# A graph layer with eight experts: first layer in 16-bit halves, column bounds by sums of magnitudes, and a third output buffer for the experts

**Trace summary.** The page is one execution under the profiler, slowest core; times in us unless marked ns, Lnnn a source line. Parts: engine busy times, 40 slices in busy tenths (PEclk is TensorE's granted clock), DMA queues, the critical chain, the costliest instruction groups (busy, mean ns, idle before and its releaser), DMA issues.

```text
span 659.8 us, 10249 instructions
## 1 busy us (share of the span) xinstructions
PE 565.7 (86%) x3671; PEld 438.5 (66%) x3672; DVE 412.6 (63%) x777; ACT 298.3 (45%) x569; POOL 251.4 (38%) x215
## 2 busy tenths in 40 slices
PE   2598989999999999999999999706999899999900
PEld 1486878756657666666766665705889788889800
DVE  5655866777468769876974321886566575554542
ACT  0264646524242233224222203356676676767662
POOL 4242312303043007003300610206477778787663
PEclk9999989999899999999999999856999999999965
DMA  9361300020021111220211223796588989999894
GB/s 239 71 167 36 118 0 1 6 70 0 2 64 48 49 49 48 62 79 3 81 60 49 62 80 117 260 305 193 117 183 168 190 187 194 187 205 196 176 175 64
DMA packets 41441, 71.87 MB, mean 109 GB/s; under 512 B 11084, under 2 KB 15316, under 8 KB 41000
## 3 DMA queue, kind: packets, MB, share of 16 engines
q0 software_dynamic: 12864, 29.74, 22.8%
q1 hardware_dynamic: 27009, 36.81, 19.4%
q10 hardware_dynamic: 1518, 4.66, 2.5%
HBM read 46.07 MB, written 26.17 MB: 109 GB/s over the span
## 4 chain that ended last, share of the span: by engine, by line
PE 59%; DMA 14%; ACT 7%; DVE 7%; POOL 6%; issue 5%; SPq 1%; ACTq 1%; POOLq 0%; DVEq 0%
PE psum L1302 26%; PE psum L1286 9%; DMA out_x<-y,target_i 7%; PE psum L1222 7%; PE psum L1339 7%; POOL out_x L580 4%; PE psum L1433 3%; DMA Wg_sb<-in_L_ffn_Wg 3%; PE psum L1444 3%; POOL xg L573 2%; DMA x_in<-in_x 2%; DVE stat L817 1%; ACT y L780 1%; ACT h L657 1%; PE psum L1410 1%
## 5 line engine op out<-in xcount | busy, mean ns | idle before, releaser
L965 DVE TENSOR_TENSOR hot_key<-iota_key,key_w 128x1200 f16<-128x1200 f16 x125 | 115.5, 924 | 67.7 <-PE psum L1286 66.9
L639 ACT ACTIVATE counts<-psum 128x400 bf16<-128x400 f32 x125 | 61.6, 507 | 152.2 <-PE psum L1286 151.9
L580 POOL DMA_INDIRECT out_x<-y,target_i x54 | 90.4, 1673 | 37.3 <-ACT y L780 13.4
L1302 PE MATMUL psum<-counts,z_hi 125*128 125x500 bf16 x400 | 102.2, 376 | 2.2 <-ACT h L657 1.6
L1302 PE MATMUL psum<-counts,z_lo 125*128 125x500 bf16 x400 | 101.5, 376 | 0.0
L547 POOL TENSOR_TENSOR h_lo<-h,h_hi 128x500 fp32r<-128x500 f32 x16 | 23.5, 1499 | 167.9 <-ACT h_hi L664 167.9
L965 DVE TENSOR_TENSOR hot_lo<-iota_lo,lo_w 128x768 f16<-128x768 f16 x125 | 83.6, 668 | 0.0
L1286 PE MATMUL psum<-hot_key,hot_lo 128*128 128x200 f16 x750 | 81.8, 249 | 0.7 <-ACT counts L639 0.7
L1286 PEld LDWEIGHTS psum<-hot_key,hot_lo 128*128 128x128 f16 x750 | 66.1, 98 | 21.5 <-ACT counts L639 0.9
L1222 PE MATMUL psum<-W_sb,xT 128*125 128x256 f32 (+1 forms) x320 | 76.1, 392 | 0.0
L573 POOL DMA_INDIRECT xg<-xt_d,token_i x56 | 58.4, 1042 | 39.7 <-DVE token_i L1122 23.0
(11 more groups left out here) (229 smaller groups left out, 1062.0 us busy)
## 6 DMA issues: line engine op xcount, KB each, us to landing
w_raw<-in_L_ffn_W SPq DMA_DIRECT2D x16, 512.0 KB, 6.3
b_now<-in_L_ffn_b SPq DMA_DIRECT2D x27, 256.0 KB
x_res<-in_x SPq DMA_DIRECT2D x20, 224.0 KB
out_x<-x SPq DMA_DIRECT2D x20, 224.0 KB
xt_d<-xt SPq DMA_DIRECT2D x20, 224.0 KB
x_in<-in_x SPq DMA_DIRECT2D x2, 1120.0 KB
x_in<-in_x ACTq DMA_DIRECT2D x1, 1120.0 KB
W_sb<-in_L_gnn_W ACTq DMA_DIRECT2D x1, 1024.0 KB, 8.0
```

The source lines that it names most:

```text
L580: pool.indirect_dma_start(out=out[:, :], in_=y[:, k % 2, i], in_offset=None, out_offset=bass.IndirectOffsetOnAxis(ap=target_i[:, 2 * k + i ...
L639: act.activation(counts[:, it % 2, :, place:place + W], psum[:, WIN + w % 2, 0:MW].rearrange("p (w h) -> p h w", w=W), ACT.Copy).then_inc( ...
L965: ins = dve.tensor_tensor(hot[:, w % RING].rearrange("p s (n two) -> p s n two", two=2), iota[:].rearrange("p (o n two) -> p o n two", o=1 ...
L1302: ins = mm(psum[:, AGG + c, 0:GN], half[:, t, c * 128:(c + 1) * 128], counts[0:P, g % 2, t], start=(t == 0 and n == 0), stop=(t == T - 1 a ...
```

**Old kernel.**

- time, median of 3: 665.39 us
- profiled execution: time, span: 661.56 us, 659.8 us
- busy in the span: PE, PEld: 565.7, 438.5 us
- busy in the span: DVE, ACT, POOL: 412.6, 298.3, 251.4 us
- PE busy in 420 to 460 us: 15.95 us
- PE busy in 520 to 560 us: 38.14 us
- PE busy in 600 to 660 us: 25.57 us

**Reference program.**

```python
# x: 2500 x 512; src, dst: 80000 edges, sorted by dst; 8 experts of 512 -> 256 -> 512, two per row
h = layernorm(x)
h = h + segment_sum(h[src], dst)               # sum over neighbours
x = x + relu(h @ gW1 + gb1) @ gW2 + gb2
t = layernorm(x)
gate = softmax(t @ Wg); topv, topi = top_k(gate, 2); topv /= topv.sum() + 1e-6
for e in range(8):
    out += (gelu(t @ eW1[e] + eb1[e]) @ eW2[e] + eb2[e]) * score[:, e:e + 1]
x = x + out
```

**Patch.** The first layer multiplies 16-bit halves: rows and weights are each split in a high and a low half, and three products (high by high, high by low, low by high) are summed. VectorE writes the low half of the transposed rows (low_columns). The column bound of gW1 comes from a sum of magnitudes, taken on TensorE over 16-bit magnitudes, in place of a maximum. The gate columns are scaled too. Wg, gW1 and gb2 are loaded so that one partition reads one contiguous piece. The rows come in six batches, and the flag is computed ahead of the fifth batch. In the hand-over the last five normalisations go to ScalarE, and the split of the weights of experts 3 and 4 comes later. In the expert stage y has three buffers, the first block is turned from the gathered rows themselves, and the adds of a block wait for the two blocks before it only as far as expert changes ask.

```diff
-BATCHES = ((0, 2), (2, 5), (5, 10), (10, 15), (15, 20))
+YB = 3
+PAD = 2 * YB * 128
+BATCHES = ((0, 1), (1, 3), (3, 6), (6, 10), (10, 15), (15, 20))
...
+            sp.dma_start(Wg_sb[:], Wg.rearrange("(p k) e -> p k e", k=KC)).then_inc(S["wg_in"], 16)
             for cut in CUTS:
                 sp.dma_start(dst_i[cut], dst.rearrange("(p e) -> p e", p=P)[cut]).then_inc(S["dst_in"], 16)
-            sp.dma_start(Wg_sb[:], Wg.rearrange("(k p) e -> p k e", p=128)).then_inc(S["wg_in"], 16)
...
             def let_add(k):
-                if k == 3:
+                if k == YB + 1:
                     sp.wait_ge(S["waits_known"], 1)
-                if k >= 2:
-                    sp.wait_ge(y_out[k % 2], 32 * (k // 2))
-                if k in (1, 2):
-                    sp.wait_ge(y_out[(k - 1) % 2], 32)
-                elif k >= 3:
-                    landed = sp.value_load(landed_i[0:1, k:k + 1], min_val=32, max_val=32 * NB)
-                    sp.wait_ge(y_out[(k - 1) % 2], landed)
+                landed = {back: sp.value_load(landed_i[0:1, back - 1, k:k + 1], min_val=32, max_val=32 * NB)
+                          for back in (1, 2) if k - back >= YB}
+                for back in (1, 2):
+                    if k >= back:
+                        sp.wait_ge(y_out[(k - back) % YB], landed[back] if back in landed else 32)
                 sp.sem_inc(S["rows_free"], 1)
...
-                if k + XB + 1 <= NB:
+                if k + XB + 1 < NB:
                     gather(k + XB + 1)
...
-                act.activation(xT[:, t % 2], psum[:, SM + t % 2, 0:KC * P], ACT.Copy).then_inc(S["xn_T_ready"], 1)
+                act.activation(xT_top[:, t % 2], psum[:, SM + t % 2, 0:KC * P], ACT.Copy).then_inc(S["xn_T_ready"], 1)
...
             std2(G - 2, 3)
-            split_high(0)
+            split_high_up(0)
             std2(G - 1, 0)
+            norm2(G - 2, 3)
...
-
-            split_high(3)
-            split_high(4)
 
             act.wait_ge(S["at_tile_ready"], 1)
             act.activation(token_part[:, :, 0], at_tile[:], ACT.Copy, scale=iota_p[:]).then_inc(S["parts_ready"], 1)
+            split_high(3)
...
+            def low_columns(t):
+                dve.wait_ge(S["xn_T_ready"], t + 1)
+                if t >= 2:
+                    dve.wait_ge(S["z_done"], t - 1)
+                dve.tensor_tensor(xT_rest[:, t % 2], psum[:, SM + t % 2, 0:KC * P], xT_top[:, t % 2], ALU.subtract).then_inc(S["xn_low_ready"], 1)
...
+            low_columns(6)
             close_rows()
-            statistics(3)
             dve.wait_ge(S["flaws_done"], 1)
             dve.tensor_scalar(flag_i[:], psum[0:1, WIN, 510:511], 1.0, None, ALU.min).then_inc(S["range_ready"], 2)
...
             def first_layer(t):
...
-                for b, columns in enumerate(HALVES):
+                trio = ((xT_top, W1_hi), (xT_top, W1_lo), (xT_rest, W1_hi))
+                for n, (x_, w_) in enumerate(trio):
+                    if n == 1 and t == 0:
+                        pe.wait_ge(S["first_lo_ready"], KC)
+                    if n == 1 and 1 <= t < T - 1:
+                        turn_normal(t + 1)
+                    if n == 2:
+                        pe.wait_ge(S["xn_low_ready"], t + 1)
                     for k in range(KC):
-                        ins = mm(psum[0:P, AGG + 2 * (t % 2) + b, 0:columns.stop - columns.start], xT[:, t % 2, k * P:(k + 1) * P],
-                                 W1_sb[:, k, columns], start=(k == 0), stop=(k == KC - 1))
+                        for b, columns in enumerate(HALVES):
+                            ins = mm(psum[0:P, AGG + 2 * (t % 2) + b, 0:columns.stop - columns.start], x_[:, t % 2, k * P:(k + 1) * P],
+                                     w_[:, k, columns], start=(n == 0 and k == 0), stop=(n == 2 and k == KC - 1))
                 ins.then_inc(S["z_done"], 1)
```

More of the change, by code:

```diff
@@ L60 @@
 FAR, PAST = -1.0e4, 6.0e4
+MID = N // 2
 EPS = 1e-5
 ROUND = 12582912.0
-EXPONENT, MAGNITUDE = 255 << 23, (1 << 31) - 1
-LEAST, MOST_W = 2.0 ** -100, 2.0 ** 100
+EXPONENT = 255 << 23
+LEAST = 2.0 ** -100
 def gnn_moe(nc, x, src, dst, gW1, gb1, gW2, gb2, Wg, eW1, eb1, eW2, eb2, out):
@@ L88, in gnn_moe @@
         ones = keep("ones", [128, 1], F32)
+        part16 = keep("part16", [128, 1], BF16)
+        one16 = keep("one16", [128, 1], F16)
+        least16 = keep("least16", [1, D], BF16)
         flag_i = keep("flag_i", [1, 1], I32)
@@ L142, in gnn_moe @@
         first_use = ExitStack()
-        W1_size = allocator(first_use)("W1_size", [128, KC, D], F32)
+        W1_raw = allocator(first_use)("W1_raw", [128, KC, D], F32)
         first_use.close()
         W2_raw = sb("W2_raw", [128, KC, D], F32)
[L146 to L149, removed]
+        W1_hi, W1_lo = (sb(n, [128, KC, DE], F16) for n in ("W1_hi", "W1_lo"))
+        w1_inverse = sb("w1_inverse", [128, D], F32)
         second_use = ExitStack()
@@ L153, in gnn_moe @@
         xn = sb("xn", [P, 3, D], F32)
-        xT = sb("xT", [128, 2, KC * P], F32)
+        xT_top, xT_rest = (sb(n, [128, 2, KC * P], F16) for n in ("xT_top", "xT_rest"))
+        abs_use = ExitStack()
+        W1_abs = allocator(abs_use)("W1_abs", [128, KC, D], BF16)
+        abs_use.close()
         z = sb("z", [P, ZF, D], F32)
+        Wg_abs = sb("Wg_abs", [128, KC, NE], F32)
+        Wg_up = sb("Wg_up", [128, KC, NE], F32)
+        gate_inverse = sb("gate_inverse", [128, NE], F32)
         stat1 = sb("stat1", [P, T, 6], F32)
@@ L172, in gnn_moe @@
         hit = sb("hit", [NW, 2, NCH], F32)
+        mid_lo = sb("mid_lo", [NW, 2], F32)
         chunk_up = sb("chunk_up", [NW, NCH], F32)
+        third_use = ExitStack()
+        wide = allocator(third_use)("wide", [P, NCH], F16)
+        third_use.close()
         chunk_down = sb("chunk_down", [NW, NCH], F32)
@@ L303, in gnn_moe @@
         x_tiles = x.rearrange("(p t) d -> p t d", t=T)
-        x_in_sems = [S["x_in_" + c] for c in "abcde"]
+        x_in_sems = [S["x_in_" + c] for c in "abcdef"]
         res_in = [S["res_in_" + c] for c in "abcd"]
@@ L308, in gnn_moe @@
         ew_in = [S[f"ew_in_{e}"] for e in range(NE)]
-        y_out = [S["y_out_a"], S["y_out_b"]]
+        y_out = [S["y_out_" + c] for c in "abc"]
         b2_in = [S["b2_in_a"], S["b2_in_b"]]
@@ L352, in _ @@
                   .then_inc(S["next_in"], 16)
-            for col, row in ((b1_col, gb1), (b2_col, gb2)):
-                sp.dma_start(col[:], row.rearrange("(k p) -> p k", p=128), allow_slow_non_contiguous=True).then_inc(S["small_in"], 16)
-            sp.dma_start(b2_row[:], gb2.rearrange("(o n) -> o n", o=1).broadcast_to([P, D])).then_inc(S["small_in"], 16)
             sp.wait_ge(S["xn_ready"], HALF)
-            load_rows(sp, 3)
+            load_rows(sp, 4)
             sp.wait_ge(S["range_ready"], 2)
@@ L433, in _ @@
             sp.wait_ge(S["agg_done"], G)
-            for e in range(3):
+            for e in range(4):
                 load_expert(e)
@@ L477, in _ @@
                 let_add(k)
-            for b in range(2):
-                sp.wait_ge(y_out[b], 32 * ((NB + 1 - b) // 2))
+            for b in range(YB):
+                sp.wait_ge(y_out[b], 32 * ((NB + YB - 1 - b) // YB))
         @block.gpsimd
@@ L485, in _ @@
             small = dict(allow_small_or_imprecise_dtypes=True)
+            pool.memset(part16[:], 2.0 ** -9)
+            pool.memset(one16[:], 1.0)
+            pool.memset(least16[:], LEAST)
             pool.memset(ones[:], 1.0)
@@ L512, in _ @@
                                pattern=[[1, W], [-1, T]], channel_multiplier=0).then_inc(S["tables"], 1)
+            for k in range(2, KC):
+                pool.wait_ge(S["first_hi_ready"], k + 1)
+                pool.tensor_tensor(W1_lo[:, k, 0:D], W1_raw[:, k], W1_hi[:, k, 0:D], ALU.subtract).then_inc(S["first_lo_ready"], 1)
             pool.wait_ge(S["chunks_known"], 1)
@@ L569, in gather @@
             def gather(k):
-                if k >= XB:
-                    pool.wait_ge(S["x_now_ready"], k - XB + 1)
+                if k == XB:
+                    pool.wait_ge(S["turned"], 2)
+                elif k > XB:
+                    pool.wait_ge(S["x_now_ready"], k - XB)
                 for i in range(2):
@@ L599, in _ @@
             step = stepper(act, S["act_step"])
-            act.dma_start(W1_sb[:, :, 0:D], gW1.rearrange("(k p) n -> p k n", p=128)).then_inc(S["w1_in"], 16)
-            for b in range(3):
+            act.dma_start(W1_raw[:], gW1.rearrange("(p k) n -> p k n", k=KC)).then_inc(S["w1_in"], 16)
+            for b in range(4):
                 load_rows(act, b)
@@ L604, in _ @@
             act.activation(table_t[:], eps_t[0:1, 0:1], ACT.Sqrt)
+            act.wait_ge(S["w1_in"], 16)
+            for k in range(2, KC):
+                act.activation(W1_abs[:, k], W1_raw[:, k], ACT.Abs).then_inc(S["w1_abs_too"], 1)
             def roots(b):
@@ L644, in std2, with norm2 @@
```

(191 more changed lines are left out.)

161 lines of the change are left out of this document (90 added, 71 removed).

**Predicted.** TensorE bounds the middle, VectorE paces the first layer's end, and GpSimd needs as much as TensorE per expert block. 665.4 - 8 (start) - 9 (products) - 5 (hand-over) - 8 (experts) = 635.4 us; predicted 635, range 622 to 648.

**After the run.** The kernel now needs 1.3% less time.

The changed kernel took 656.18 us (median of 4 runs, 655.01 to 658.03), the kernel before beside it 665.38 us: a ratio of 0.9869, with a 95% interval of 0.9833 to 0.9906. Timed again on another chip it took 655.19 us against 660.29 us, a ratio of 0.9925 (0.9901 to 0.995). So the change is worth 5 to 9 us, not 30.

A forecast was written before the change was run, and what follows sets the result against it.

The forecast's parts named there:

- the cheaper products of twenty tiles: First layer: 0.9 us less a tile, not all of it lasting; 9 us for twenty tiles, VectorE setting the pace at the end.
- the new subtraction of the low columns: Later first-layer tiles: extra VectorE work beside two windows a tile (1.26 us for the key part), so not all 0.9 us lasts.
- the first stretch: Start and first layer, 0 to 129 us: 8 us from earlier loads and flag, 9 us from cheaper products.
- The price of the products: First layer on TensorE: three 16-bit products of 2,080 columns take 2.63 us a tile instead of 3.51.
- The head start at the beginning: Start of the first layer: gate weights loaded first and the flag taken ahead of a late row batch give 8 us.
- The hand-over: Hand-over to the experts, 405 to 460 us: ScalarE builds the routing's table before preparing weights, one copy goes; about 5 us.
- The expert stage: Expert stage: third y buffer and shorter landing waits remove only stalls, and one gather pair goes; 8 us.
- The sentence on the other side: First stage 0.7 us a tile longer from added VectorE and ScalarE work, landing waits still pacing adds: 672 us; slower 0.03.

**Why the prediction was wrong.**

The forecast was 635 us, in a range from 622 to 648, with a clear gain of about 30 us; the kernel took 656.18 us. The direction was right and most of the gain is missing.

**The main cause: the new VectorE operation stands in the wrong place in VectorE's order.** The prediction counted 9 us for the cheaper products of twenty tiles. It priced the new subtraction of the low columns by the load that it adds to VectorE, and put the wait ahead of it at nothing; this is the step that failed. The changed kernel took 5.79 us a tile, where 4.97 us stood before. VectorE subtracts the low columns of the next tile before it builds this tile's windows. Those columns need ScalarE's copy, that needs the next tile's transposes, and those stand behind this tile's first product and the windows before it. So window, product, transposes, copy, subtraction and tables follow one another once a tile, and TensorE waits 14.9 us for tables that had been ready ahead before. With these two steps of VectorE exchanged (this tile's tables first, then the next tile's low columns), and nothing else, the kernel took 638.51 us, 0.9678 of the kernel before, where the changed kernel stood at 0.9869 and 0.9925; the tile took 4.12 us and the sums began 15.5 us earlier (120.3 against 135.8 us). That time is inside the forecast range. On one chip, the changed kernel took 655.19 us and the kernel with the exchange (and a further reordering that made no difference) 640.1 us. VectorE's load was not the limit: with the exchange a tile has 4.1 us busy of TensorE, 3.8 of ScalarE and 3.2 of VectorE.

In-order issue is the mechanism of this: VectorE was idle, waiting 24.0 us in total for the high columns, while the tables behind that wait could have been built. The Trainium skill says the same of the queues ("TensorE: Matmul & The Clock Gate", section "Architectural detail: the array is 16× 32×32, not 1× 128×128"): VectorE and ScalarE take their instructions strictly in order. This case's traces agree: VectorE waits those 24.0 us, and with the tables put first TensorE's wait for them is 0.7 us in place of 14.9.

**The price of the products was right.** 2.63 us for three 16-bit products was forecast from a row of another stage; the later tiles have 2.67 us (1.78 and 0.89), against 3.51 us before. But two of the three lie outside the loop that set the pace, so cheaper products could not shorten it. With the two steps exchanged they do count: the tile takes 0.85 us less than before, and the first stretch gains 11.9 of the 17 us forecast for it.

**The head start at the beginning was read rightly and then lost.** Eight us were forecast for loading the gate weights first and taking the flag earlier. The first product came at 19.2 us instead of 26.5. The first window came at 69.4 us against 69.7 before. The step that failed is that an earlier first product and an earlier flag bring an earlier first window. The windows need the flag and the gathered rows, and the traces show three places where the time went. The edge work that leads to the gather began on VectorE at 23.0 us instead of 26.2, but the low columns of two tiles now stand in its midst, the first behind a wait of 2.2 us, and the gather is issued at 33.2 us where it was 33.5. Then VectorE's statistics of five tiles, which the change puts behind the flag, come before the first tables. And TensorE, after a wait of 3.7 us for normalised rows, had a granted clock of 0.57 from 66 to 70 us, most of it the lower level of 1.2 GHz, where the kernel before had 1.00, 2.4 GHz: the two products ahead of the first window took 3.41 us, and in a later tile they take 1.78.

Holding back a load that competed with the gather made the gather land after 9.2 us instead of 14.8 and left the time at 0.988 of before (0.9805 to 0.9956), no clear gain. Putting ScalarE's square roots of two batches one tile later, with the two steps of VectorE exchanged, moved the first window from 70.4 to 67.1 us and left the ratio at 0.9681 against 0.9678. Several waits end within a few us of one another there, and taking one away shows the next. What it would take to win the 7.3 us back was not tried.

**The hand-over was right.** Forecast 5 us, measured 6.3: from the last sum to the first expert product it takes 47.5 us instead of 53.8. TensorE's wait for the table that ScalarE now builds ahead of the weights is shorter by 6.0 us. Before and after (total us, times, longest):

```profile
PE psum L1401 <- ACT token_part L738: 14.9, 1, 14.9
```

```profile
PE psum L1511 <- ACT token_part L778: 8.9, 1, 8.9
```

No run takes this part alone.

**The expert stage was over-priced, by how much is open.** Forecast 8 us, measured 3.2 in the two profiled executions. Six other traces with the same expert stage (the changed kernel again, and the five kernels with edits elsewhere) took 193.3 to 195.1 us from the first expert product to the end, 4.9 to 6.7 us less than the single trace of before (200.0 us). The prediction set 27 blocks of 6.6 us on GpSimd, 178 us, against a stage of 180 us, which would leave hardly a stall to remove; the stage took 200.0 us. GpSimd's 54 adds take 88.5 us after 90.4, its 54 gathers 57.4 after 58.4 for 56. Its wait for finished y rows fell from 13.4 to 9.4 us, and its wait for SyncE's leave to add was 11.4 before and 15.0 after. In the second trace of the changed kernel these two are 10.6 and 10.4 us, so it is not shown that the third buffer moved waiting from one place to the other. This part rests on the traces alone; no run isolates it.

```profile
POOL out_x L601 <- SPq L480: 15.0, 9, 2.7
...
POOL out_x L601 <- ACT y L823: 9.4, 6, 5.0
```

These are GpSimd's waits in the expert stage after the change, in the first trace (total us, times, longest).

**The sentence on the other side** said that the added VectorE and ScalarE work makes the first stage longer by 0.7 us a tile. A tile did become 0.82 us longer in the windows' phase, but not by added load: with the two steps exchanged the same operations fit into 4.12 us a tile. What that sentence lacked was the wait ahead of the new operation. Its 672 us are added up from nothing that it names: 0.7 us on twenty tiles would be 14 us.

**What to carry to other kernels.**

When an operation is added to an engine that runs ahead of its consumer, ask what it waits for and what stands behind it in that engine's order. A wait on this round's result, put ahead of work for this round, ends the running ahead and closes a loop over several engines, even when every one of them has idle time. In the profile, such a loop shows as a chain that repeats with the same pieces each tile, and as a producer that used to wait for a free buffer and now waits for its input. And where several waits end within a few us, price only the last; the next is right behind it.

**What the runs showed of the hardware.**

Taking TensorE work out made the kernel slower. Without 14 of 24 matmuls a tile the time rose to 680.35 us. TensorE was idle for longer between the pieces that the loop waits for (4.11 us of the 10 from 70 to 80 us, where the changed kernel has 1.59), its granted clock stood at 0.50 in stretches where it had been 1.00, and the pieces that were left took nearly twice as long (1.73 us for 0.89). The Trainium skill tells of these two levels, 1.2 and 2.4 GHz, and that how busy the engine was of late decides between them ("TensorE: Matmul & The Clock Gate", "What's actually happening"); the trace agrees, with 0.50 in the kernel with the longer idle times and 1.00 in the other.

ScalarE's normalised rows took 1.31 us a tile (0.84 before) once the columns were written in another order, from a read with a stride of four elements; it is the same operation on the same number of elements. No run takes the order back alone. It did not matter here, since with VectorE's two steps exchanged TensorE sets the pace at 4.12 us a tile. But it leaves ScalarE little room: in that kernel it is busy for 14.07 of the 15.44 us from 96.56 to 112.00 us.
